# Two of the last gates' parts from c made inside the last slot, with the sums behind it rearranged

### Which function is being tuned?

```python
h = _layernorm(x) * (1 + ca) + sa
x = x + ga * attention(h)                       # dilated, causal, 4 heads
h = _layernorm(x) * (1 + cb) + sb
x = x + gb * quantized_linear(h)                # blocks of 32
h = _layernorm(x) * (1 + ca1) + sa1
xb, z = split(h @ in_proj)                      # Mamba: conv, silu, dt, B, C
state = exp(dt * A) * state + dt * B * xb       # scan over the 1024 tokens of a sequence, 16 states
y = sum(state * C) + D * xb
x = x + ga1 * ((y * silu(z)) @ c_proj)
h = _layernorm(x) * (1 + cb1) + sb1
# a recurrence over the 4 sequences, for each of the 1024 tokens by itself
f = sigmoid(h @ wf + c @ uf + bf); i = sigmoid(h @ wi + c @ ui + bi)
c = f * c + i * tanh(h @ wc + c @ uc + bc)
x = x + gb1 * tanh(h @ wo + c_final @ uo + bo)
```

### Which lines change?

- The parts from c of two gates of the last half (numbers 3 and 4 of the last order) are made inside the last slot, at steps 10.75 and 20.75, in banks of their own; ScalarE copies them out at step 25 to a buffer that is free by then, and VectorE adds them to the finished parts from the rows, in PSUM, behind the first half of the new c.
- The part from c that TensorE made ahead of the last step's sums (step 31.75) is made behind c_proj now.
- The sum for b = 3 of the first halves goes from VectorE to GpSimd, the next from step 32.75 to a place behind the last layer norm.
- The last step's product and its sums on TensorE run in two halves.
- z of the last half uses the banks Y0, X1, X0, X1, so its waits are others; ScalarE's normed rows follow the third tanh and no longer the second.

```diff
+LAST_Z = (Y0, X1, X0, X1)
+LAST_SAVED = (3, 4)
+PART_AT = (10.75, 20.75, 25, 25)
 # TensorE, last half
+            for e, n in enumerate(LAST_SAVED):
+                yield t + PART_AT[e]
...
+                pe_gate_c(LAST_ORDER[n], X0 + e, g, True, True).then_inc(S.c_part, 1)
...
-            yield t + 31.75
-            pe.wait_ge(S.c_new, g - 1)
-            pe_gate_c(LAST_ORDER[0], LAST_GATE[0], g, True)
             yield t + 32.75
             pe.wait_ge(S.gated, 4 * g + 4)
             for q in range(2):
                 c_proj(KD - 1, q).then_inc(S.cp_mm, 1)
-            for n in (1, 2, 3):
+            for n in (0, 1, 2):
                 pe_gate_c(LAST_ORDER[n], LAST_GATE[n], g, True)
...
-            for n in (4, 5):
-                pe_gate_c(LAST_ORDER[n], LAST_GATE[n], g, True)
+            pe_gate_c(LAST_ORDER[5], LAST_GATE[5], g, True)
             pe.wait_ge(ln["ln4"].out, 2 * g + 2)
             for n in range(6):
-                pe_gate_x(LAST_ORDER[n], LAST_GATE[n], False).then_inc(S.g_mm, 1)
+                saved = n in LAST_SAVED
+                pe_gate_x(LAST_ORDER[n], LAST_GATE[n], saved, saved).then_inc(S.g_mm, 1)
 # TensorE, z
-                yield t + TIMES["pe_after"]["z"][kd]
-                if kd:
+                yield t + ((5.25, 6, 6.5, 9) if g == G - 2 else TIMES["pe_after"]["z"])[kd]
+                if g == G - 2 and kd:
+                    if kd == 1:
+                        pe.wait_ge(S.xc, 4 * G)
+                    elif kd == 2:
+                        pe.wait_ge(S.bc_sb, G)
+                    else:
+                        pe.wait_ge(S.z_ev, 4 * (g + 1) + 2)
+                elif kd:
                     pe.wait_ge(S.z_ev, 4 * (g + 1) + kd)
 # TensorE, sums of the products
-            if q == 0:
+            if m == G * STEPS - 1:
+                pe.wait_ge(S.prod, m + 1 + q)
+            elif q == 0:
 # ScalarE, z (the tanh reads z_bank) and last half
-                yield t + TIMES["act_after"]["z_tanh"][kd]
+                yield t + ((5.75, 7, 7.75, 9) if g == G - 2 else TIMES["act_after"]["z_tanh"])[kd]
-                if kd == 1 and g >= 0:
+                if kd == (2 if g == G - 2 else 1) and g >= 0:
+            for e in range(len(LAST_SAVED)):
+                yield STEPS * g + PART_AT[2 + e]
...
+                act.activation(c_parts[:, e, :], ps[:, X0 + e, :], ACT.Copy).then_inc(S.c_part, 1)
 # VectorE
-            yield t + 31.75
-            dve_sum(0)
-            yield t + 32.75
-            dve_sum(1)
+            dve_sum(1)                      # behind the last layer norm, ahead of dve_sum(2)
             dve_sum(2)
+            def whole(e):
+                n = LAST_SAVED[e]
+                dve.wait_ge(S.g_mm, 6 * g + n + 1)
+                x = ps[:, LAST_GATE[n], :]
+                dve.tensor_tensor(x, x, c_parts[:, e, :], ALU.add).then_inc(S.c_part, 1)
             for mt in range(KE):
+                if mt:
+                    dve.wait_ge(S.c_part, 4)
+                    whole(0)
+                    whole(1)
+                for q in (slice(0, 2),) if m < G * STEPS - 1 else (slice(0, 1), slice(1, 2)):
+                    dve.tensor_tensor(inp[:, m % RING, q, :], states_of(m)[:, q, :], c_at[:, m % 3, q, :], ALU.mult).then_inc(S.prod, 1)
 # GpSimd, behind its four products of the first halves
+            b = OUT_ORDER[0]
+            pool.wait_ge(S.fin_gate_pool, 1)
+            pool.tensor_tensor(xrs[0][b], xrs[0][b], pxs[0][b], ALU.add).then_inc(S.fin_pool, 1)
```

More of the change, by code:

```diff
@@ L102 @@
 FIRST_CONV = (X0, X1, Y0, 2)
-OUT_ORDER = (3, 0, 1, 2)
+LAST_Z = (Y0, X1, X0, X1)
+OUT_ORDER, SUMS = (3, 0, 1, 2), 3
 LAST_CPROJ, LAST_GATE, LAST_PX, LAST_OM = (Y0, X0), (X1, 0, 1, 2, 3, Y), (Y0, Y), 0
 LAST_ORDER, LAST_TANH = (0, 2, 4, 1, 3, 5), {1: X0, 2: 2}
+LAST_SAVED = (3, 4)
 LOADS = ["cin_in", "wmodc_in", "wmod0_in", "wo_in", "ffn_in", "cpw_in", "wmod1_in", "small_in", "wn_in", "wq_in", "wk_in", "attn_in", "ssm_in",
@@ L115 @@
          "modrow_step", "masks_bf", "wq_step", "wq_mm", "ffnT", "negA", "c0", "halved", "dt_mm",
-         "sp_first", "first_dt", "first_row", "sums_open", "wo_gated", "ffn_gated", "cp_gated"]
+         "sp_first", "first_dt", "first_row", "wo_gated", "ffn_gated", "cp_gated"]
 ATTENTION = ["q_mm", "k_mm", "q_ev", "k_ev", "v_mm", "s_mm", "nmax", "e_ev", "rsum", "v_ev",
@@ L119 @@
              "ffn_mm", "ffn_tmp", "res1"]
-MAMBA = ["pad", "xb_mm", "xc_init", "conv", "xc", "z_mm", "z_tanh", "z_ev", "bc_mm", "bc_sb", "softplus", "spare",
+MAMBA = ["pad", "xb_mm", "xc_init", "conv", "xc", "z_mm", "z_tanh", "z_ev", "c_part", "bc_mm", "bc_sb", "softplus", "spare",
          "dt_copy", "u", "dt_cut", "first_decay", "to_add"]
@@ L123 @@
 RECURRENT = ["cp_mm", "cp_tmp", "resA", "g_mm", "g_ev", "g_sig", "px_mm", "px", "c_f", "i_g", "c_new"]
-END = ["om", "om_bias", "fin_add", "fin_tanh", "fin_gate_pool", "fin_gate_dve", "fin_sum", "out"]
+END = ["om", "om_bias", "fin_add", "fin_tanh", "fin_gate_pool", "fin_sum", "fin_pool", "out"]
 LN = namedtuple("LN", "stats aggr step nb hn mm out")
 SITES = ("ln1", "ln2", "ln3", "ln4")
+PART_AT = (10.75, 20.75, 25, 25)
 def in_time(chains, scan_part, first, last):
@@ L264, in build @@
         gates1 = rowmod
+        c_parts = hB3
         mod_d = nc.dram_tensor("mod_scratch", (B, 6, E), F32).ap()
@@ L286, in before, with z_bank @@
             return STEPS * (h - 1) - LEAD
+        def z_bank(h, kd):
+            return LAST_Z[kd] if h == G - 1 else Y0
         def after(g):
@@ L413, in sp_final @@
             for n, b in enumerate(OUT_ORDER):
-                sp.wait_ge(S.fin_sum, n + 1)
+                if n:
+                    sp.wait_ge(S.fin_sum, n)
+                else:
+                    sp.wait_ge(S.fin_pool, 1)
                 sp_out(0, b)
@@ L419, in sp_final @@
             for n, b in enumerate((1, 2)):
-                sp.wait_ge(S.fin_sum, B + n + 1)
+                sp.wait_ge(S.fin_sum, SUMS + 2 * n + 2)
                 sp_out(1, b)
             for q in range(2):
-                sp.wait_ge(S.fin_sum, B + 3 + q)
+                sp.wait_ge(S.fin_sum, SUMS + 5 + q)
                 sp.dma_start(d["out"][B - 1, TH:T, :].rearrange("(p j) e -> p j e", j=JH)[:, 2 * q:2 * q + 2, :],
@@ L538, in pe_first @@
             pe.matmul(ps[:, Y, :], identF[:], wqT[:, 0:2, :, :].rearrange("p h k v -> p (h k v)"), start=True, stop=True,
-                      skip_group_check=True).then_inc(S.sums_open, 1)
+                      skip_group_check=True)
             pe_idle(9)
@@ L711, in pe_z, with pe_gate_x @@
             for k in range(KE):
-                x = pe.matmul(ps[:, Y0, :], inw[:, k, DI + kd * P:DI + (kd + 1) * P], hB3[:, k, :],
+                x = pe.matmul(ps[:, z_bank(h, kd), :], inw[:, k, DI + kd * P:DI + (kd + 1) * P], hB3[:, k, :],
                               start=(k == 0), stop=(k == KE - 1))
             x.then_inc(S.z_mm, 1)
-        def pe_gate_x(n, bank, first):
+        def pe_gate_x(n, bank, first, alone=False):
             gate, mt = "fic"[n // 2], n % 2
@@ L720, in pe_gate_x, with pe_gate_c @@
                 x = pe.matmul(ps[:, bank, :], gw[gate][:, k, mt * P:(mt + 1) * P], hA[:, k, :],
-                              start=(first and k == 0), stop=(not first and k == KE - 1))
+                              start=(first and k == 0), stop=((alone or not first) and k == KE - 1))
             return x
-        def pe_gate_c(n, bank, g, first):
+        def pe_gate_c(n, bank, g, first, alone=False):
             gate, mt = "fic"[n // 2], n % 2
@@ L749, in c_proj @@
                 return x
+            for e, n in enumerate(LAST_SAVED):
+                yield t + PART_AT[e]
+                if e == 0:
+                    pe.wait_ge(S.c_new, g - 1)
+                    pe.wait_ge(S.bc_sb, G)
+                    pe.wait_ge(S.xc, 4 * G)
+                    pe.wait_ge(S.z_ev, 4 * G)
+                pe_gate_c(LAST_ORDER[n], X0 + e, g, True, True).then_inc(S.c_part, 1)
             for q in range(2):
@@ L853, in pe_after @@
                 yield t + TIMES["pe_after"]["om"]
+                pe.wait_ge(S.c_part, 4)
                 pe.wait_ge(S.c_new, g + 1)
@@ L1141, in act_after @@
                 act.wait_ge(S.z_mm, 4 * (g + 1) + kd + 1)
-                act.activation(sz[:, kd, :], ps[:, Y0, :], ACT.Tanh, scale=0.5).then_inc(S.z_tanh, 1)
-                if kd == 1 and g >= 0:
+                act.activation(sz[:, kd, :], ps[:, z_bank(g + 1, kd), :], ACT.Tanh, scale=0.5).then_inc(S.z_tanh, 1)
+                if kd == (2 if g == G - 2 else 1) and g >= 0:
                     for j in (0, 2):
@@ L1215, in act_last @@
             g = G - 1
+            for e in range(len(LAST_SAVED)):
+                yield STEPS * g + PART_AT[2 + e]
+                act.wait_ge(S.z_mm, 4 * G)
+                act.wait_ge(S.c_part, 2)
+                act.activation(c_parts[:, e, :], ps[:, X0 + e, :], ACT.Copy).then_inc(S.c_part, 1)
             yield STEPS * G + 1
```

(20 more changed lines are left out.)

### Where does the old version spend its time?

One profiled execution on the slowest core, in us unless ns is written; L12 is line 12 of the kernel. 1 busy time (PEld: TensorE's weight loads), 2 busy tenths in 40 slices (PEclk: granted clock), 3 DMA queues, 4 the chain that ended last, 5 costly groups with the idle time before them and its releaser, 6 DMA issues.

```text
span 1270.1 us, 12563 instructions
## 1 busy us (share of the span) xinstructions
PE 1145.3 (90%) x3612; PEld 641.0 (50%) x3612; DVE 1159.2 (91%) x1136; ACT 794.3 (63%) x1443; POOL 980.9 (77%) x711
## 2 busy tenths in 40 slices
PE   7989678998999899998999899998999899889896
PEld 4636333654457444764457444764457444443454
DVE  3868999999999999899999999899999999999987
ACT  2256567765785677855786678855786666645522
POOL 3216886889788988989778888989778896876852
PEclk9999989999999999999999999999999999989999
DMA  8308588876878677876768588866868686989922
GB/s 280 118 15 301 188 268 286 275 233 234 278 234 291 214 275 276 296 233 235 279 219 302 207 276 286 290 230 239 281 228 292 204 279 222 306 314 351 369 84 99
DMA packets 92308, 313.87 MB, mean 247 GB/s; under 512 B 10432, under 2 KB 15680, under 8 KB 91984
## 3 DMA queue, kind: packets, MB, share of 16 engines
q1 hardware_dynamic: 89936, 306.26, 70.1%
q10 hardware_dynamic: 2304, 6.82, 1.6%
HBM read 301.73 MB, written 11.31 MB: 246 GB/s over the span
## 4 chain that ended last, share of the span: by engine, by line
PE 46%; DVE 19%; POOL 16%; ACT 9%; issue 8%; DMA 2%; SPq 0%; DVEq 0%; POOLq 0%; ACTq 0%
PE ps L874 14%; DVE ps L1691 11%; POOL arena L1914 9%; PE ps L585 5%; PE ps L808 4%; PE ps L593 3%; PE ps L631 2%; DVE arena L1697 2%; PE ps L707 2%; PE ps L720 2%; PE ps L712 2%; PE ps L735 2%; ACT arena L898 2%; ACT ps L1254 2%; PE ps L728 1%
## 5 line engine op out<-in xcount | busy, mean ns | idle before, releaser
L1914 POOL TENSOR_TENSOR arena<-arena 128x1024 f32<-128x1024 f32 x255 | 600.7, 2364 | 139.9 <-PE ps L874 115.2
L1691 DVE TENSOR_TENSOR_SCAN ps<-ps,arena 128x1024 f32<-128x1024 f32 (+1 forms) x257 | 585.9, 2280 | 29.6 <-ACT ps L1254 16.7
L874 PE MATMUL ps<-arena,identF 128*128 128x512 f32 x1024 | 484.0, 604 | 46.7 <-DVE arena L1697 29.7
L1254 ACT ACTIVATE ps<-arena,negA 128x512 f32<-128x512 f32 x512 | 332.8, 684 | 89.6 <-DVE arena L1697 83.9
L874 PEld LDWEIGHTS ps<-arena,identF 128*128 128x128 f32 x1024 | 190.8, 193 | 266.6 <-issue 209.5
L1697 DVE TENSOR_TENSOR arena<-ps,arena 128x1024 f32<-128x1024 f32 x256 | 312.0, 1219 | 5.9
L889 ACT ACTIVATE arena<-arena,rnln 128x256 f32<-128x256 f32 x118 | 61.9, 590 | 42.5 <-POOL rnln L1724 25.7
L631 PE MATMUL ps<-arena,inw 128*128 128x512 f32 x128 | 60.0, 614 | 11.7 <-ACT arena L898 9.6
L712 PE MATMUL ps<-arena,inw 128*128 128x512 f32 x128 | 62.0, 608 | 3.3 <-DVE arena L1421 3.3
L1266 ACT ACTIVATE arena<-ps 128x2 f32<-128x2 f32 x128 | 22.1, 172 | 67.9 <-DVE arena L1697 67.4
L898 ACT ACTIVATE arena<-ps,modT 128x512 f32<-128x512 f32 x43 | 51.7, 1264 | 13.7 <-PE ps L458 11.6
(11 more groups left out here) (219 smaller groups left out, 1715.7 us busy)
## 6 DMA issues: line engine op xcount, KB each, us to landing
arena<-bc_scratch SPq DMA_DIRECT2D x511, 512.0 KB, 5.0
arena<-in_x SPq DMA_DIRECT2D x16, 256.0 KB, 6.8
arena<-in_x SPq DMA_DIRECT2D x8, 512.0 KB, 8.9
xr_scratch<-arena SPq DMA_DIRECT2D x6, 512.0 KB, 6.7
px_scratch<-arena SPq DMA_DIRECT2D x6, 512.0 KB, 6.3
out_x<-arena SPq DMA_DIRECT2D x5, 512.0 KB, 2.6
arena<-bc_scratch SPq DMA_DIRECT2D x9, 256.0 KB, 3.7
woT<-in_woT SPq DMA_DIRECT2D x4, 512.0 KB, 9.4
```

What stands on the lines that cost most here:

```text
L874: x = pe.matmul(ps[:, Y, :], identF[:], inp[:, m % RING, q, :], start=False, stop=(i == BLOCK_STEPS - 1 and q == 1), skip_group_check=True)
L1254: x = act.activation(ps[:, 2 * (m % 2) + q, :], dt[:, kd, :], ACT.Exp, scale=negA[:, kd, 2 * i + q:2 * i + q + 1])
L1691: x = dve.tensor_tensor_scan(states, states, inp[:, m % RING, q, :].rearrange("p q t -> p (q t)"), 0.0, ALU.mult, ALU.add)
L1914: x = pool.tensor_tensor(inp[:, m % RING, :, :], u[:, kd:kd + 1, :].broadcast_to([P, 2, TH]), b_at[:, m % 3, :, :], ALU.mult)
```

### What were the times without the change?

| | before |
|---|---|
| median of 3 runs | 1270.52 us (1269.77 to 1271.7) |
| the profiled execution | 1271.65 us, span 1270.1 us |
| TensorE busy | 1145.3 us (90%) |
| VectorE busy | 1159.2 us (91%) |
| GpSimd busy | 980.9 us (77%) |
| ScalarE busy | 794.3 us (63%) |
| granted clock, mean | 0.984 |

### Faster or slower?

About level: a run takes 0.2% less time than it did.

| | before | after |
|---|---|---|
| median | 1270.47 us (1268.83 to 1272.05, 17 runs) | 1268.3 us (1265.77 to 1270.08, 17 runs) |
| ratio | | 0.998 (95% interval 0.9974 to 0.9986) |
| the profiled execution | 1271.65 us, span 1270.1 us | 1265.77 us, span 1264.5 us |
| TensorE, VectorE busy | 1145.3, 1159.2 us | 1140.8, 1155.2 us |
| GpSimd, ScalarE busy | 980.9, 794.3 us | 982.6, 795.0 us |

The change makes the kernel 0.2% faster, about 2.5 us by the ratio. So two traces cannot be subtracted here as they stand. What can be read from them is each stretch by itself, and whether it repeats in other traces.

What follows compares the result with a forecast made beforehand. Three stretches were to decide: VectorE in the last slot, TensorE at the scan's end, and VectorE and ScalarE to the new c. Savings of 1.8 + 1.1 + 1.0 = 3.9 us gave 1266.6 us, 8 times in 10 between 1264.7 and 1269.0.

Steps and rivals of the forecast that it cites:

- z in three banks: Last slot: VectorE's 2.26 us wait for the third z's tanh mostly goes, saving 1.8 us, as broadcast loads near the DMA's limit.
- The last sums in halves, with no part from c before them: Scan's end on TensorE: the product in halves lets the last sums end near 1226.4 instead of 1227.53, 1.1 us less.
- One part from c instead of two ahead of the parts from the rows: Behind the scans: saves 1.72 us on TensorE, about 0.7 us lost on VectorE and ScalarE to the new c, 1.0 stays.
- No cost in the slot: Last slot: two times 1.72 us more TensorE work stays hidden, since GpSimd works some steps ahead of the scan.
- The output stage behind only shifts: After the new c: the output stage moves in time only, with no gain or loss counted.
- The way to the other side: Last slot: two parts delay sums and scans by 3.4 us, z hold-up moves to loads, 1271.8 us; no separate chance given.

### Why was the prediction right, and where its terms were off?

The forecast was 1266.6 us, from a sum of 3.9 us, with a range of 1264.7 to 1269.0 us. Measured were 1268.3 us, 2.2 us less than before by the medians and 2.5 us over all runs. The direction and the range held, but the gain was about 0.6 of the forecast. That the time fell inside the range is in part luck: two terms were better than forecast, one was worse, and a loss at the end of the execution was not forecast at all.

The main cause of the gain is that TensorE, which VectorE waits for in two places, is freed in both. Behind the last scan two of its parts from c are gone and the last sums start earlier, so that the parts from the rows begin 2.53 us sooner; 1.5 us of this are left at the end. In the last slot three banks for z take away the wait for the only bank, worth 2.65 us in one trace and about 1.4 us in another. Both are needed. With the two parts from c put back behind the scans alone, the kernel took 1270.33 us where the kernel before took 1271.08 us and the changed kernel 1268.81 us in the same series; with one bank for z put back alone it took 1270.27 us. By the means these are 2.1 us (1.2 us to either side) and 1.2 us (1.0 us to either side) more than the changed kernel, so the runs show that each counts and not which of them counts for more.

Step by step:

- z in three banks, forecast at 1.8 us because VectorE waited 2.26 us there. The mechanism was right and the trace gave more, 2.65 us from one scan to the next. Part of that mechanism was TensorE's clock, which the forecast did not name: with one bank the granted clock was at its lower level behind the wait of 3.27 us (0.50 to 0.54 in three traces), and the next four matmuls and six sums took 3.1 us more than at the upper level. But the change turned the wait into another one: TensorE, no longer behind, stood 2.85 us for ScalarE's D * x, and in three of four traces that had this wait its granted clock fell to the lower level right behind it. Six sums then took 4.1 to 4.5 us instead of 3.15 us, and 0.2 to 1.2 us of the gain went back. Filled with unused matmuls, the wait left the clock at its upper level and the whole 2.65 us in the trace. The forecast took 0.5 us off for the DMA; what took something off was the clock.
- The last sums in halves, with no part from c before them, forecast at 1.1 us. It was 0.80 us. The step that was off is the end of the sums: they ended 2.05 us behind the first half of the product, where the forecast allowed 1.75 us.
- One part from c instead of two ahead of the parts from the rows, forecast at 1.72 us less 0.7 us for VectorE. TensorE's side was 1.73 us. VectorE's adds and its moved sum cost only 0.12 us. They made the first half of the new c later, but its second half waits for TensorE's last part from the rows, which ended near 1244.1 us; the adds were done at 1243.6 us, and ScalarE's last gate ended 0.84 us behind that part where it was 0.73 us before. The term was 1.6 us, not 1.0 us.
- No cost in the slot, forecast. It held: with one bank for z and the two parts in the slot, the way from the ninth scan of the slot to the last one took 90.65 us, and 91.14 and 90.57 us in the two traces of the kernel before, which has no parts there. The way to the other side that the forecast feared, with the scans held up by 3.4 us, did not come.
- The output stage behind only shifts, said the forecast. This step failed: the end of the execution is 0.9 us longer, 3.7 us behind the last VectorE instruction instead of 2.8 us. It is so in all four traces of kernels that have the two parts in the slot, and in none of the four of kernels that have not. In the four a code packet is fetched while the last output is on its way, and the last output packets come late. The line of GB/s over 40 slices of the last 4.5 us shows it, first for the changed kernel, then for it with the two parts from c put back behind the scans:

```profile
GB/s 0 0 0 291 400 400 437 400 364 437 400 364 510 364 291 346 346 382 455 346 346 383 382 419 400 346 346 128 0 18 0 18 18 36 18 0 0 0 0 0
```

```profile
GB/s 510 364 328 510 37 0 0 0 0 0 0 0 473 364 364 473 364 364 437 400 473 328 510 237 292 455 400 328 455 346 346 382 419 346 382 346 37 0 0 0
```

The small numbers near the end of the first line are output packets of 2 KB each, one at a time. The queues of the changed kernel show the code packet ahead of them, first from 1262.3 to 1263.3 us, then from 1263.3 us to the end, where q1 is the queue of the outputs (packets, MB, share of the DMA engines' time):

```profile
q1 hardware_dynamic: 168, 0.28, 76.3%
q14 instruction: 1, 0.01, 1.9%
```

```profile
q1 hardware_dynamic: 7, 0.01, 3.4%
```

The last two output transfers took a median of 3.4 us from issue to landing, and 2.7 us in the kernel before:

```profile
out_x<-arena SPq DMA_DIRECT2D x2, 256.0 KB, 3.4
```

```profile
out_x<-arena SPq DMA_DIRECT2D x2, 256.0 KB, 2.7
```

The kernel before fetches a last code packet too, but 1.3 us behind the end of its span. The queues from 1270.1 to 1272.5 us have it alone:

```profile
q14 instruction: 1, 0.01, 0.9%
```

So do its second trace and the changed kernel with the two parts put back behind the scans, and the trace of the kernel before with only z changed has none there. The Trainium skill says in "Runtime: NRT & Kernel Launch", section "Instruction fetch mechanics", that an engine's code is streamed in blocks and that crossing a block is mostly hidden; here the code packet fell among the last output packets, and the 0.9 us beside it were not hidden. That the packet is what costs the 0.9 us is argued from eight traces side by side: no run moved the code packet alone.

Added up from the traces, the terms are 2.65 + 0.80 + 1.73 - 0.12 - 0.9 = about 4.2 us, less 0.2 to 1.2 us where the clock falls behind the new wait, so 3 to 4 us. The runs say 2.5 us, with 0.5 us to either side. What is left open is most of a microsecond. A fall of the clock near 1196 us, behind a wait for a gate that the kernel before has too, went with 0.7 to 0.8 us more to the last scan in the three traces in which it came, and it came in none of two traces of before and none of two of the changed kernel, so traces cannot say how often either has it. The first trace of before was 0.5 us longer there without a fall. And executions of the same kernel reach the last slot up to 1.3 us apart.

### What carries over to other kernels?

Work behind the last loop step that needs only old data is worth nearly its full length there and nothing inside a loop in which its engine has room: 3.43 us of matmuls cost 3.3 us up to the new c behind the loop, and inside it nothing that the traces show. A changed program can have a code packet among its last output packets, so look at the end of the execution too. When a wait of TensorE is removed, look for the next one: an engine that was behind and has caught up stands at the next hand-over, and its clock may fall there. For a change of a few tenths of a per cent compare traces stretch by stretch, at common marks, and take more than one of each kernel.

### What did the runs show of the hardware?

- TensorE's clock fell behind a wait of 3.27 us in all three traces that have it. It fell behind a wait of 2.85 us in three traces and did not in one, in kernels with the same wait; behind 2.31 us it stayed up in both traces of before and fell in the changed kernel with unused matmuls in the earlier wait (granted clock 0.58 from 1196 to 1200 us). So the same code meets a fall in one execution and not in the next. The Trainium skill, "TensorE: Matmul & The Clock Gate", section "Part 1: The HAM clock gate (the "warmup" mystery)", says that the point at which the clock rises varies between runs of one kernel; in these traces the fall varies too, so no single trace tells a typical gain.
- Behind a fall the instructions of one sum with 512 columns, 0.43 us apart at the upper level, made six in 4.51 us instead of 3.15 us.
- The two halves of the last product (128 x 512 each) took 1.29 us where the whole took 1.22 us, so cutting it cost 0.07 us. The first half was done after 0.70 us, which let the next engine start 0.5 us earlier.
- In four traces a code packet of 0.01 MB came among the last output packets, and the last outputs landed 0.7 us later by the median than in the kernel before (3.4 us against 2.7 us).
